# Eight graphs through four graph layers: later waits for the low parts, other PSUM banks for the last graphs, and new orders

## The diff under test

Four things are changed. In `qk`, `v2`, `h@7`, `hW@6` and `hW@7` TensorE waits for the low part of the data only ahead of the round that reads it; in `qk` the rounds are reordered so that this is the last one. `h@7` is written to bank 7 instead of 4, `hW@6` to bank 5 and `hW@7` to bank 6 instead of 2 and 3. The signal `x2T` becomes `x2T_high`. All four orders and the order of the loads are new; stages and loads are the same ones.

```diff
 "P": (
-  "qk@0 v@0 scores@0 bW scores@1 bvo qk@2 probsT0@0 bWT probsT1@0 v@2 M@0 wa ctx@0 scores@2 gram o@0 probsT1@1 probsT0@1 bias2 sT@0",
+  "qk@0 v@0 scores@0 bW scores@1 bvo bWT qk@2 probsT0@0 probsT1@0 M@0 v@2 ctx@0 wa scores@2 o@0 gram probsT1@1 probsT0@1 bias2 sT@0",
...
-  "h@4 v2@6 x2T@7 hT@4 mx@5 s2@6 u@7 hW@3 v2@7 y2@6 y3@3 s2@7 h@5 y2@7 mx@6 hT@5 hW@4 h@6 y3@4 mx@7 hW@5 hT@6 h@7 y3@5 hT@7 hW@6 hW@7",
+  "x2T@7 y3@2 mx@5 s2@6 u@7 hW@3 v2@7 hT@4 y2@6 y3@3 s2@7 h@5 y2@7 mx@6 hT@5 hW@4 h@6 y3@4 mx@7 hW@5 hT@6 h@7 y3@5 hT@7 hW@6 hW@7",
   "y3@6 y3@7",
 "V": (
-  "x0_low wqk@0 wqk@1 wqk@2 wqk@3 qbias mask0@0 mask1@0 mask1@1 rsum0@0 mask0@1 wa rsum1@0 bo HT@0 w2c rsum1@1 rsum0@1 wa_sum mask0@2",
+  "wqk@0 x0_low wqk@1 wqk@2 wqk@3 qbias mask1@0 mask0@0 rsum1@0 mask1@1 mask0@1 rsum0@0 bo HT@0 wa w2c rsum0@1 rsum1@1 sumadj",
...
 LOADS = (
-    "x0T0 wq0 wq1 wk1 wk0 wv cols adj0 x0T1 w2 b1h w1l wo bv x0_0 rows adjT w1 adj x0T2 wqk2 b1l x0T3 x0_2 wv2 bv2",
+    "x0T0 wq0 wk0 wq1 wk1 wv bv cols x0T1 b1l adj0 w2 wo w1l x0T3 b1h rows adjT x0T2 x0_0 adj wv2 wqk2 x0_2 w1 bv2",
 )
...
+        def b_h(g):
+            return b_l3(g - 1) if g == GRAPHS - 1 else b_l3(g)
+        def b_hW(g):
+            return ps[:, {GRAPHS - 2: 5, GRAPHS - 1: 6}.get(g, 2 + g % 2), 0:DIM]
...
-            def split_terms(dst, left, right, count, bias=False):
-                terms = [(c, l, r) for l, r in ((0, 0), (0, 1), (1, 0)) for c in range(count)]
+            def split_terms(dst, left, right, count, bias=False, low=None, order=((0, 0), (0, 1), (1, 0))):
+                terms = [(c, l, r) for l, r in order for c in range(count)]
...
                 for c, l, r in terms:
+                    if low and (c, l, r) == (0, *order[-1]):
+                        pe.wait_ge(signal(low[0]), low[1])
...
             def qk(g):
-                pe.wait_ge(signal("x0_low"), p) if p else pe.wait_ge(signal("x0_first_low"), 1)
+                low = ("x0_low", p) if p else ("x0_first_low", 1)
+                pe.wait_ge(signal("x0_high"), p + 1)
...
-                                           lambda r, c: x0s[:, g % 4:g % 4 + 2, r, c, :], KD)
+                                           lambda r, c: x0s[:, g % 4:g % 4 + 2, r, c, :], KD, low=low, order=((0, 0), (1, 0), (0, 1)))
...
             def v2_of(g):
-                pe.wait_ge(signal("x2T_low"), g + 1)
+                pe.wait_ge(signal("x2T_high"), g + 1)
...
             def h_of(g):
-                pe.wait_ge(signal("mx_low"), g + 1)
+                pe.wait_ge(signal("mx_high"), g + 1)
+                if g == GRAPHS - 1:
+                    pe.wait_ge(signal("relu"), g)
+                else:
+                    pe.wait_ge(signal("mx_low"), g + 1)
...
             def hW(g):
-                pe.wait_ge(signal("hT_low"), g + 1)
+                pe.wait_ge(signal("hT_high"), g + 1)
+                if g < GRAPHS - 2:
+                    pe.wait_ge(signal("hT_low"), g + 1)
...
-                split_terms(ps[:, 2 + g % 2, 0:DIM], lambda l, c: hs[:, g % 2, l, c, :], lambda r, c: w2_s[:, r, c, :], KH).then_inc(signal("z3_written"), 1)
+                split_terms(b_hW(g), lambda l, c: hs[:, g % 2, l, c, :], lambda r, c: w2_s[:, r, c, :], KH, low=("hT_low", g + 1) if g >= GRAPHS - 2 else None).then_inc(signal("z3_written"), 1)
```

More of the change, by code:

```diff
@@ L359, in x2T_low @@
                 r = g % 2
-                pool.wait_ge(signal("x2T"), g + 1)
+                pool.wait_ge(signal("x2T_high"), g + 1)
                 if g > 1:
@@ L548, in u_of @@
             def u_of(g):
-                pe.wait_ge(signal("x2T"), g + 1)
+                pe.wait_ge(signal("x2T_high"), g + 1)
                 for f in range(KD):
@@ L560, in v2_of @@
                 pe.wait_ge(signal("bias2_low"), 1)
-                split_terms(b_l2(g)[:, 0:DIM + 2], lambda l, c: x2s[:, g % 2, l, c, :], lambda r, c: wv2_s[:, r, c, :], KD).then_inc(signal("v2_written"), 1)
+                split_terms(b_l2(g)[:, 0:DIM + 2], lambda l, c: x2s[:, g % 2, l, c, :], lambda r, c: wv2_s[:, r, c, :], KD, low=("x2T_low", g + 1)).then_inc(signal("v2_written"), 1)
             def scores2(g):
@@ L589, in h_of @@
             def h_of(g):
-                pe.wait_ge(signal("mx_low"), g + 1)
+                pe.wait_ge(signal("mx_high"), g + 1)
[3 more added lines that the diff above has]
+                    pe.wait_ge(signal("mx_low"), g + 1)
                 pe.wait_ge(signal("w1_parts"), 2)
                 pe.wait_ge(signal("b1_parts"), 2)
-                split_terms(b_l3(g), lambda l, c: mxs[:, g % 2, l, c, :], lambda r, c: w1_s[:, r, c, :], KD, True).then_inc(signal("h_written"), 1)
+                split_terms(b_h(g), lambda l, c: mxs[:, g % 2, l, c, :], lambda r, c: w1_s[:, r, c, :], KD, True, ("mx_low", g + 1) if g == GRAPHS - 1 else None).then_inc(signal("h_written"), 1)
             def h_transposed(g):
@@ L844, in x2_transposed @@
                 nc.scalar.activation(x2T[:, g % 2], chunks(b_l2(g), KD), ACT.Copy)
-                nc.scalar.activation(x2s[:, g % 2, 0], chunks(b_l2(g), KD), ACT.Copy).then_inc(signal("x2T"), 1)
+                nc.scalar.activation(x2s[:, g % 2, 0], chunks(b_l2(g), KD), ACT.Copy).then_inc(signal("x2T_high"), 1)
             def u_copy(g):
@@ L877, in relu @@
                     act.wait_ge(signal("mean_varh"), g - 1)
-                nc.scalar.activation(hrel[:, g % 2], b_l3(g), ACT.Relu).then_inc(signal("relu"), 1)
+                nc.scalar.activation(hrel[:, g % 2], b_h(g), ACT.Relu).then_inc(signal("relu"), 1)
             def hT_high(g):
@@ L1168, in z3_of @@
                     dve.wait_ge(signal("y3"), g - 1)
-                nc.vector.scalar_tensor_tensor(z3[:, r], ps[:, 2 + r, 0:DIM], rstd["h"][:, r:r + 1], bWT[:, :], ALU.mult, ALU.add).then_inc(signal("z3"), 1)
+                nc.vector.scalar_tensor_tensor(z3[:, r], b_hW(g), rstd["h"][:, r:r + 1], bWT[:, :], ALU.mult, ALU.add).then_inc(signal("z3"), 1)
             def res4(g):
```

## What the kernel has to compute

```python
x = _layernorm(x + L0(x, adj))   # 8-head attention, scores * (adj + adj), softmax, Wo
x = _layernorm(x + L1(x, adj))   # s = x w a; A = exp(leaky(8 tanh((s_i + s_j)/8))) * adj, row-normalised; A x w
x = _layernorm(x + L2(x, adj))   # adj * exp(q k^T), row-normalised, times the values
x = _layernorm(x + L3(x, adj))   # relu(D^-1 H B^-1 H^T x W1 + b1), norm, the same with W2, + x
```

## The kernel as it stood

| what | value |
| --- | --- |
| median of 3 runs | 143.72 us |
| the profiled execution's own time | 143.26 us |
| span of its slowest core, core 4 | 141.5 us (the eight cores: 137.7 to 141.5) |
| PE busy | 127.8 us, 90% |
| DVE, ACT, POOL busy | 110.7, 90.5, 91.2 us |
| PE idle from 0 to 36 us | 7.6 us |
| PE idle from 126 to 137 us | 1.4 us |
| from 137 us to the end | 4.5 us without a matmul |
| first row of the chain of waits | PE 32%; POOL 20%; issue 17%; SPq 10%; DMA 10%; DVE 6% |

### Profiler output for the unedited kernel

How to read it: one execution, slowest core, us unless ns; L and a number is a source line. 1 busy time by engine, 2 the same in 40 slices (tenths; PEclk the granted TensorE clock), 3 DMA queues, 4 the chain that set the end, 5 groups by cost and what they waited for, 6 DMA issues and landing times.

```text
span 141.5 us, 3884 instructions; the slowest of 8 cores (137.7 to 141.5 us)
## 1 busy us (share of the span) xinstructions
PE 127.8 (90%) x1118; PEld 115.7 (82%) x1118; DVE 110.7 (78%) x476; ACT 90.5 (64%) x302; POOL 91.2 (64%) x178
## 2 busy tenths in 40 slices
PE   5984898659999999999999999999999999999850
PEld 5974878549799899998979889889989899887820
DVE  0540663986899888989999889899999978699871
ACT  4135499698989999997987977453654373423100
POOL 4023436083898799849787699855899466828621
PEclk9999999999999999999999999999999999999995
DMA  3689999950000000000000000000000001011112
GB/s 94 153 190 222 159 267 342 366 136 17 0 0 5 2 2 0 7 0 0 7 0 0 5 0 2 5 2 0 2 19 25 0 0 37 5 37 37 39 37 74
DMA packets 5400, 8.12 MB, mean 57 GB/s; under 512 B 898, under 2 KB 3458, under 8 KB 5380
## 3 DMA queue, kind: packets, MB, share of 16 engines
q1 hardware_dynamic: 5380, 7.88, 20.3%
HBM read 6.83 MB, written 1.05 MB: 56 GB/s over the span
## 4 chain that ended last, share of the span: by engine, by line
PE 32%; POOL 20%; issue 17%; SPq 10%; DMA 10%; DVE 6%; POOLq 1%; ACT 1%; DVEq 0%; ACTq 0%
PE ps L436 14%; SPq L263 10%; DMA wqk_raw<-wqk_dram 10%; POOL rstd L349 5%; PE ps L492 4%; POOL vareps L341 3%; POOL x3b L404 3%; POOL x2b L390 2%; PE ps L552 2%; POOL x2s L287 2%; PE ps L481 2%; PE ps L505 2%; PE ps L529 1%; DVE statsh L997 1%; PE ps L637 1%
## 5 line engine op out<-in xcount | busy, mean ns | idle before, releaser
L804 ACT ACTIVATE probs<-probs,neg_max 128x128 f32<-128x128 f32 x64 | 24.8, 392 | 0.2
L332 POOL TENSOR_TENSOR probs<-probs,rsum 128x512 f32<-128x512 f32 x16 | 16.8, 1058 | 10.0 <-DVE rsum L1031 10.0
L1019 DVE CUSTOM_DVE_ANT_0 probs<-ps,adj_s 128x128 f32<-128x128 f32 x64 | 14.8, 286 | 7.5 <-PE ps L481 6.6
L349 POOL TENSOR_TENSOR rstd<-vareps,minus_half 128x1 f32<-128x1 f32 x32 | 18.0, 561 | 1.9
L1008 DVE TENSOR_SCALAR x<-x,mv,rstd 128x256 f32<-128x256 f32 x32 | 14.9, 464 | 2.2 <-POOL rstd L349 1.9
L341 POOL TENSOR_TENSOR vareps<-mv,eps 128x1 f32<-128x1 f32 x32 | 6.5, 204 | 13.1 <-DVE mv L1003 12.9
L997 DVE BATCH_NORM_STATS2 stats<-x 128x6 f32<-128x256 f32 x32 | 13.4, 419 | 0.2
L436 PE MATMUL ps<-x0s,wqk_s 128*128 128x256 f32 x96 | 12.6, 286 | 0.6 <-DVE wqk_s L907 0.4
L436 PE MATMUL ps<-w_s,hs 128*128 128x256 f32 x96 | 13.1, 285 | 0.0
L436 PEld LDWEIGHTS ps<-x0s,wqk_s 128*128 128x128 f32 x96 | 11.8, 191 | 1.2 <-issue 0.6
L436 PE MATMUL ps<-w_s,mxs 128*128 128x512 f32 x48 | 12.5, 395 | 0.0
(11 more groups left out here) (162 smaller groups left out, 361.2 us busy)
## 6 DMA issues: line engine op xcount, KB each, us to landing
x0T<-xT_dram SPq DMA_DIRECT2D x4, 256.0 KB, 10.9
w_raw<-w_dram SPq DMA_DIRECT2D x2, 512.0 KB, 12.0
out_dram<-x SPq DMA_DIRECT2D x8, 128.0 KB, 1.9
x<-x_dram SPq DMA_DIRECT2D x1, 768.0 KB, 15.1
wqk_raw<-wqk_dram SPq DMA_DIRECT2D x4, 128.0 KB, 4.3
wvo_raw<-wvo_dram SPq DMA_DIRECT2D x2, 256.0 KB, 8.2
adjT_s<-adjT_dram SPq DMA_DIRECT2D x1, 512.0 KB, 13.3
wqk_raw<-wqk_dram SPq DMA_DIRECT2D x1, 512.0 KB, 14.4
```

What stands on the lines that cost most here:

```text
L332: nc.gpsimd.tensor_tensor(probs[:, r, s], probs[:, r, s], rsum[:, r, s].to_broadcast([128, 4, N]), ALU.mult).then_inc(signal(f"probs{half} ...
L349: power = nc.gpsimd.tensor_tensor(rstd[n][:, r:r + 1], vareps[n][:, r:r + 1], minus_half[:, :], ALU.pow)
L804: last = nc.scalar.activation(probs[:, r, slot, :], probs[:, r, slot, :], ACT.Exp, bias=neg_max[:, r, slot:slot + 1], accum_out=row_sum[:, ...
L1019: last = nc.vector.tensor_tensor_reduce(probs[:, r, slot, :], ps[:, slot // 2, N * (slot % 2):N * (slot % 2) + N], adj_s[:, g], 1.0, LOWES ...
```

## Forecast, written ahead of the run

TensorE was taken to bound the kernel; head +0.1 us (up to 0.3 more if scores@2 waits for v@2's copy) and tail -0.2 us sum to about 0: 143.7 us, range 142.0 to 145.4 us.

## Timing with the edit

New time over old: 0.984, so faster.

The changed kernel takes 141.66 us (median of 10 runs, the lowest 139.88) against 143.76 us for the kernel before: a ratio of 0.984, with a 95% interval of 0.979 to 0.989. It is 1.6% faster, where no change was forecast. The profiled execution of the kernel after took 141.22 us, with a span of 139.4 us on its slowest core, core 3, and spans of 137.1 to 138.2 us on the seven others.

What follows compares the result with a forecast made beforehand.

Steps and rivals of the forecast that it cites:

- TensorE never stops in the middle, 30.00 us busy of 30.00, so waiting later can bring nothing there: Middle of the kernel: TensorE always busy, matmul count unchanged, waits for low parts already covered by other graphs' work; no gain.
- The landing of adjT pins M@0 at 26.91 us, so v@2 behind it costs 1.68 us: Head: adjT lands as before, so moving v@2 behind M@0 costs 1.68 us; the wait grows from 1.21 to about 2.9 us.
- v@2 and o@0 fill gram's wait of 1.55 us for its transfer, wqk2: Head: v@2 (1.68 us) and o@0 (1.06 us), now ahead of gram, fill its wait, winning back 1.55 us.
- The tail gains 0.2 us: Tail: the last two hW take 3.33 us with no visible low-part wait to remove; given -0.2 us.
- The 0.6 us ahead of hT@7: Tail: TensorE's 0.63 us ahead of hT@7 hang on res4@5, which stays in the same bank.
- The strongest way to the other side: Slower case: TensorE out of step with VectorE and GpSimd, 0.5 us per graph, 4 us total; slower by over 2%: 11%.

## Afterwards

### Why the forecast of no change was wrong

The main cause: the new orders and the later waits gain only together. Both give 0.984. The waits and banks alone gave 1.010, the orders and loads alone 1.017. The new orders put some low parts so late that TensorE stands at them, if it still waits ahead of the first round: with the orders and loads alone it stood 0.56 us at v2@4, 0.88 us at h@7 and 0.21 us at hW@7. With the later waits most of this is gone, and the stages follow each other more closely than before. From the start of the stage bias2, at 30 to 34 us, to the end of the last matmul the eight cores took 102.1 to 102.7 us before, 101.7 to 102.4 with the waits and banks alone, 103.9 to 104.0 with the orders and loads alone, and 101.0 to 101.1 with both. How much of this is the banks was not measured; for h@7 it is the wait, as told next.

- **TensorE never stops in the middle, 30.00 us busy of 30.00, so waiting later can bring nothing there.** This is the step that failed. From bias2 to the last matmul, busy time fell from 101.16 to 100.24 us with 888 matmuls in both. Short waits at the changes of stage had been drawn as busy: in the kernel before, the same transpose was followed by the same stage after 0.32 us at one place and 0.20 us at another, with no idle time shown at either. Of the 1.0 us gained there, 0.28 us is at the last two hW; the other 0.7 us is put down to such gaps, and the gaps that are not shown as idle, summed over that stretch, did fall from 1.3 to 0.6 us on core 4. For the old orders the step was nearly true, as the waits and banks alone gained about 0.2 us; the mistake was to price the waits under the old orders, although the orders changed too. With the low part of h@7 awaited early again in the otherwise unchanged kernel after, in its new bank, that stretch took 1.26 us longer.
- **The landing of adjT pins M@0 at 26.91 us, so v@2 behind it costs 1.68 us.** Wrong, and read from one core. VectorE waited for adjT on 2 of 8 cores before (0.59 and 2.27 us). On the others M@0 started at 24.1 to 26.1 us, right behind v@2. After, it started at 23.2 to 23.9 us on seven cores and at 25.6 on the eighth; the longest wait ahead of it was 1.11 us, where 2.9 us had been forecast. So moving v@2 behind it looks like a plain exchange, not a cost; no run moved v@2 alone.
- **v@2 and o@0 fill gram's wait of 1.55 us for its transfer, wqk2.** Right in kind for the cores whose transfers are late, which as a rule end last. bias2 came 3.4 us behind the start of gram, right at the landing of wqk2, on such a core before (34.27 - 30.86) and 2.8 us in the kernel after. With gram alone put back ahead of o@0 the ratio went to 0.996 (0.988 to 1.004), more than these 0.6 us explain; there the clock fell too on the core that ended last. On cores with early transfers the head gained nothing: bias2 at 29.9 to 31.3 us on the four earliest cores before, 30.9 us on the earliest after.
- **The tail gains 0.2 us.** The size was right: 3.33 to 3.05 us for the last two hW, also with the waits and banks alone (3.04). The forecast saw no wait there to remove, so it gave no reason for the 0.2 us; the time that went had again been drawn as busy. The 0.6 us ahead of hT@7 stayed, as said.
- **The strongest way to the other side: new orders put the engines out of step, 147.7 us.** This danger is real and showed when a part of the change was missing: 1.017 with the orders alone, 1.024 with only the loads put back, 1.021 with only TensorE's first line put back. The whole fits together; its parts don't gain by themselves.

The terms add up to -1.0 us for the stretch from bias2 on and -0.6 us for the head of a late core, -1.6 of the measured -2.1 us. The other 0.5 us is not explained. It is less than the measurement resolves (0.979 to 0.989 is plus or minus 0.7 us), and how late a transfer lands differs from run to run: the latest landing of wqk2 among the eight cores was 30.8 us in the profile before, 29.1 us after, and 31.0 us with gram ahead of o@0 and the loads of the kernel after.

### What to carry to other kernels

A busy share of 100% on TensorE doesn't mean that it runs at its pace: compare the starts of stages, or the time of a fixed list of stages between two marks, which in the kernel after was the same within 0.1 us on eight cores (within 0.7 us before), while the times of whole executions varied by 1 to 2%. A short gap can be judged only against the same pair of stages elsewhere. Where waits and orders change together, the waits have to be priced in the new order. On eight cores, read each core's waits for transfers before a landing is taken as fixed, and put work that is ready, here o@0, ahead of the stage that waits for the latest transfer.

### What the hardware showed that was not expected

A long wait in the head can cost more than its length, since the clock can fall with it. In the kernel with gram ahead of o@0, TensorE stood for 4.09 us on core 2. While it stood the granted clock began to fall (0.61 from 28 to 31 us), and the work behind it ran at half the clock:

```profile
30.00:34.00 4.00, 2.94 (x7) 2.38 (x8) 1.75 (x16) 1.65 (x8) 0.00 (x0) 0.50 0.19 71
```

gram took 3.78 us instead of 1.99, and o@0 1.63 instead of 1.06. The granted clock of 0.50 is the 1.2 GHz level; from 24 to 28 us and from 36 to 40 us it was 1.00, the 2.4 GHz level. Not every wait did this: behind the 1.55 us for wqk2 on core 4 of the kernel before, gram took 1.99 us. The profiled execution of the kernel after has a fall without one long wait, on core 3, where TensorE was busy for 2.08 us of the stretch from 8 to 12 us and its longest wait there was 1.92 us:

```profile
8.00:12.00 4.00, 2.08 (x18) 1.88 (x16) 0.89 (x3) 2.13 (x6) 1.26 (x1) 1.00 0.98 273
12.00:18.00 6.00, 5.16 (x34) 4.67 (x35) 0.95 (x9) 1.65 (x4) 2.01 (x2) 0.51 0.86 150
```

That core began bias2 at 33.2 us, the others at 30.9 to 32.0, and it alone set the time of that execution. The Trainium skill, in "TensorE: Matmul & The Clock Gate", Part 1, says that the gate passes either half of the clock's pulses or all of them, by how busy the engine has been. The 0.50 and 1.00 here agree.

The same transfer lands at very different times on the eight cores of one execution: VectorE's first use of adjT was held until 25.02 us on core 4 of the kernel before, while core 3 had begun it at 20.57 us without a wait.
